# Who copies the transposed probabilities and the transposed input out of their bank: ScalarE or VectorE

## The chip, the core and the metric

One Trainium2 chip; the kernel runs on one of its cores. The metric is the device time of one execution in microseconds. The core's engines have queues of their own and run unsynchronized but for semaphores: TensorE (PE in the profile), VectorE (DVE), ScalarE (ACT), GpSimd (POOL), and SyncE (SP), which issues the DMAs. Each engine takes its instructions strictly in the order of its program. A wait stands in that order too: what is behind it waits as well. TensorE writes its results to PSUM, in eight banks, from which VectorE and ScalarE copy or compute them.

## The reference

Two sequences of 1024 tokens with 128 features pass through a feed-forward-like stack, one full attention, and the same stack again. Each stack has six layers, and each layer has a windowed attention with 16 heads and a gated feed-forward part:

```python
for i in range(DEPTH):
    x = attn_layer(shift_tokens(x), Wqkv[i], q_scale[i], k_scale[i], Wo[i]) + x
    x = ffn_layer(shift_tokens(x), ln_g[i], ln_b[i], W1[i], b1[i], W2[i], b2[i]) + x
```

`attn_layer` projects to q, k and v, gives q and k unit length per head with a scale, rotates them, and attends within windows of 32 tokens to the window itself and the one before:

```python
q = l2norm(q) * qs
k = l2norm(k) * ksc
q = q * cos * scale + rotate_half(q) * sin * scale
k = k * cos * inv + rotate_half(k) * sin * inv
sim = jnp.einsum('bhwie,bhwje->bhwij', bq, bk2) * QK_SCALE
sim = jnp.where(mask, -jnp.finfo(sim.dtype).max, sim)
attn = jax.nn.softmax(sim, -1)
out = jnp.einsum('bhwij,bhwje->bhwie', attn, bv2)
```

Around it stands x + 0.5 * stack(layernorm(x)), then x + attention(layernorm(x)), then x + 0.5 * stack(layernorm(x)).

## The kernel before

The tokens are 16 tiles of 128. The windowed attention of a layer is a software pipeline of slots: one slot is one tile (of 16) by one group of four heads (of four), 64 slots a layer. An iteration p (ITERS = 8) is two tiles, so eight slots j = 0 to 7; `slot_loop` runs the iterations 0 to 7 and a ninth, `last`, that only empties the pipeline. There are 12 layers, so 768 slots. In the code `g = j % 4` is the group and `par = j // 4` the tile of the iteration.

A slot j does a different stage of different work items, by fixed lags: the projection and squares of item j; the transposes of the rotated q and k of item j-3 (LAG_T); scores of j-4 (LAG_S); exponentials of j-5 (LAG_EXP); the transposes of the probabilities of j-6 (LAG_PT); the probability times value product of j-7 (LAG_AV). Semaphores link the engines, and each engine's order is written out by hand in its own `slots`:

- TensorE: projection `by_parts` (L380 to L382 into b_qk), probability product L430 (into b_out), value product L443 (into b_v), in g = 1 the transpose of the next tile's input L455, the two transposes of probabilities L458 (both into b_pt, in separate columns), four transposes of q and k L466, the mask product L481 and the scores L488 (b_s).
- ScalarE: square L615; logarithm L619 and norm L621 of the item before; four exponentials L634 with their accumulated sums; copy of values L644; in g = 1 the copy of the input XTF L651; the copy of probabilities PT L655; in g = 1 the rounded high part XTH L658; the copies of q and k L665 to L669.
- VectorE: rotation products L863 to L865; in g = 2 the low part XTL L868; in g = 0 the staging XST L876; in g = 2, from the second iteration on, the residual update L885 to L894, in j = 6 longer by the carried row L890 and L892; reciprocal of the sums L900; maximum L904 and bias L907; in the last iteration a `burst` of the coming feed-forward part's layer norm; sum of squares L911 and guard L915.
- GpSimd: scaling of the probabilities L338 behind the reciprocal; rotation sum L343; the norm on k L350.

In the last iteration the bursts take up to 11 steps a slot from the fourth slot on, and include the statistics (L753 to L780) and the normalized tiles XN (L792), which TensorE transposes (L375) after its last probability product. PT has two buffers, XTF three, PR four. The guard writes SSC for ScalarE's logarithm; the reciprocal waits for the exponentials (`exp_done`).

Of the kernel before, what the change touches and what calls it, by code (L numbers as in the profile page):

```python
# [13 lines left out]
ACT = mybir.ActivationFunctionType  # L14
AX = mybir.AxisListType

P = 128
# [19 lines left out]
LAG_T, LAG_S, LAG_EXP, LAG_PT, LAG_AV = 3, 4, 5, 6, 7  # L37
# [8 lines left out]
def build(nc, x, wq, wk, wv, wqkv, wvt, qk_rows, qk_swap_rows, wo, ln_g, ln_b, w1, b1, w2, b2,  # L46
          rope_cos, rope_sin, ident, masks, out):
    with ExitStack() as ctx:
        def sb(name, shape, dt=F32):
            return ctx.enter_context(nc.sbuf_tensor(name, shape, dt))  # L50

        def ps(name, shape=(P, 512)):
            return ctx.enter_context(nc.psum_tensor(name, list(shape), F32))
# [45 lines left out]
        XTF = sb("XTF", [P, 3, P])  # L99
# [17 lines left out]
        PT = sb("PT", [P, 2, 2, P])  # L117
# [29 lines left out]
        PTPS, OUTP = [ps(n) for n in ("b_pt", "b_out")]  # L147
        QKP, XTP = QK2[:, 0, :], PTPS[:, 2 * P:3 * P]
# [19 lines left out]
        probsT_done = sem("probsT_done"); av_done = sem("av_done")  # L168
# [4 lines left out]
        probsT_ready = sem("probsT_ready")  # L173
# [32 lines left out]
        def active(j, lag, first, last):  # L206
            return not (first and j < lag) and not (last and j >= lag)
# [386 lines left out]
        def _(act):  # L594
            A = nc.scalar.activation
# [9 lines left out]
            def slots(L, half, U, p, first, last):  # L605
                S, T = int(U * UNROLL), int(U * 2)
                XB = int(T + L + half)
                for j in range(UNROLL):
                    b = j % 2
                    g, par = j % GROUPS, j // GROUPS  # L610
                    if not last:
                        act.wait_ge(qk_done, S + j + 1)
                        if not (first and j < 2):
                            act.wait_ge(summed, S + (j - 1))
                        A(SQ[:, b, :], QK2[:, b, :], ACT.Square).then_inc(squared, 1)  # L615
                    if active(j, 1, first, last):
                        s = j - 1
                        act.wait_ge(rn_guard, S + (s + 1))
                        A(LNS[:, s % 2, :], SSC[:, s % 2, :], ACT.Ln).then_inc(rn_log, 1)  # L619
                        act.wait_ge(rn_log, S + (s + 1))  # L620
                        A(RN[:, s % UNROLL, :], LNS[:, s % 2, :], ACT.Exp, scale=-0.5).then_inc(rn_step, 1)  # L621
                    if first and j == 0:
                        act.wait_ge(wvo_done, int(L + 1))
                        for n, bank in enumerate((SA, PTPS)):
                            A(WVO[:, 0:2, 2 * n:2 * n + 2, :].rearrange("p i g c -> p g i c"), bank[:, :].rearrange("p (g i c) -> p g i c", g=2, i=2), ACT.Copy).then_inc(wvo_ready, 1)
                    if active(j, LAG_EXP, first, last):
                        s = j - LAG_EXP
                        act.wait_ge(bias_ready, S + (s + 1))
                        if not (first and s < 2):
                            act.wait_ge(probsT_done, S + (s - 1))  # L630
                        for hh in range(2):
                            for pr in range(2):
                                i = 2 * hh + pr
                                e = A(PR[:, s % 4, :, i, :], S2[:, hh, pr * KEYS:(pr + 1) * KEYS].rearrange("p (a b) -> p a b", a=2), ACT.Exp, bias=BIAS[:, s % 2, i:i + 1],  # L634
                                      scale=RN[:, s % UNROLL, 2 * pr + hh:2 * pr + hh + 1], accum_out=SUM[:, s % 2, i:i + 1])
                            e.then_inc(exp_done, 1)
                    if active(j, LAG_V, first, last):
                        s = j - LAG_V
                        w, spar = s % WINS, (s // GROUPS) % 2
                        act.wait_ge(v_done, S + (s + 1))  # L640
                        read = s - w - GROUPS + (GROUPS if w == WINS - 1 else 0)
                        if not (first and read <= 0):
                            act.wait_ge(av_done, S + read)
                        A(VR[:, spar * WINS + w, :], VPS[:, :], ACT.Copy).then_inc(v_ready, 1)  # L644
                    if active(j, LAG_PT, first, last):
                        s = j - LAG_PT
                        act.wait_ge(probsT_done, S + (s + 1))
                    nt = (2 * p + par + 1) % 3
                    if g == 1 and not last:
                        act.wait_ge(xT_done, XB + par + 2)  # L650
                        A(XTF[:, nt, :], XTP[:, :], ACT.Copy).then_inc(xT_full, 1)  # L651
                    if active(j, LAG_PT, first, last):
                        if not (first and s < 2):
                            act.wait_ge(av_done, S + (s - 1))
                        A(PT[:, s % 2, :, :], PTPS[:, 0:2 * P].rearrange("p (a b) -> p a b", a=2), ACT.Copy).then_inc(probsT_ready, 1)  # L655
                    if g == 1 and not last:
                        act.wait_ge(xT_full, XB + par + 2)
                        A(XTH[:, 1 - par, :], XTF[:, nt, :], ACT.Copy).then_inc(xT_high, 1)  # L658
                    if active(j, LAG_T, first, last):
                        s = j - LAG_T  # L660
                        sg, spar = s % GROUPS, (s // GROUPS) % 2
                        act.wait_ge(rotT_done, S + (s + 1))
                        if not (first and s < 2):
                            act.wait_ge(scores_done, S + (s - 1))
                        A(QT[:, s % 2, :, :], TPS_[:, 0:2 * P].rearrange("p (a b) -> p a b", a=2), ACT.Copy)  # L665
                        kps = TPS_[:, 2 * P:4 * P].rearrange("p (a b) -> p a b", a=2)
                        if spar:
                            A(KT[:, sg * 2:sg * 2 + 2, 0:WIN], kps[:, :, P - WIN:P], ACT.Copy, scale=KEEP[:, bass.ds(p + (s // UNROLL), 1)])
                        A(KT[:, sg * 2:sg * 2 + 2, WIN + spar * P:WIN + (spar + 1) * P], kps, ACT.Copy).then_inc(qkT_ready, 1)  # L669
# [55 lines left out]
            for half in range(2):  # L725
# [3 lines left out]
                for l in range(0, LAYERS):  # L729
                    L = half * LAYERS + l  # L730
# [5 lines left out]
        def _(dve):  # L736
# [99 lines left out]
            def slots(L, half, U, p, first, last, early=None):  # L836
                S, T = int(U * UNROLL), int(U * 2)
# [4 lines left out]
                def slot(j, burst):  # L842


                    b = j % 2
                    g, par = j % GROUPS, j // GROUPS
# [30 lines left out]
                    if active(j, LAG_AV, first, last) and (j - LAG_AV) % GROUPS == GROUPS - 1:  # L877

                        s = j - LAG_AV
                        tt = p * 2 + (s // GROUPS)  # L880
                        dve.wait_ge(av_done, S + (s + 1))
                        o = OUTP[:, 0:P].rearrange("p (a b) -> p a b", a=1)
                        xt = X[:, bass.ds(tt, 1), :]
                        odd = (s // GROUPS) % 2
                        dve.tensor_tensor(XSF[:, bass.ds(tt, 1), 0:DH], o[:, :, 0:DH], xt[:, :, 0:DH], ALU.add).then_inc(half_f, 1)  # L885
                        if odd:

                            cp = p + (s // UNROLL)
                            rows = slice(P - WIN, P)
                            dve.tensor_tensor(CARRY[rows, bass.ds(cp, 1), :], o[rows, :, DH:P], X[rows, bass.ds(tt, 1), DH:P], ALU.add).then_inc(carried, 1)  # L890
                            dve.wait_ge(carried, int(U * 2 + ((s // UNROLL) * 2 + 1)))
                            dve.tensor_scalar(CARRY[rows, bass.ds(cp, 1), :], CARRY[rows, bass.ds(cp, 1), :], KEEP[rows, bass.ds(cp, 1)], None, ALU.mult).then_inc(carried, 1)  # L892
                        dve.wait_ge(half_f, T + (s // GROUPS + 1))
                        dve.tensor_tensor(xt, o, xt, ALU.add).then_inc(x_tile, 1)  # L894
                    if active(j, LAG_EXP, first, last):
                        s = j - LAG_EXP
                        dve.wait_ge(exp_done, S2C + (2 * s + 2))
                        if not (first and s < 2):
                            dve.wait_ge(probs_ready, S + (s - 1))
                        dve.reciprocal(RSUM[:, s % 2, :], SUM[:, s % 2, :]).then_inc(recip_done, 1)  # L900
                    if active(j, LAG_S, first, last):
                        s = j - LAG_S
# [142 lines left out]
            for half in range(2):  # L1045
# [11 lines left out]
                for l in range(0, LAYERS):  # L1057
                    L = half * LAYERS + l
# [58 lines left out]
```

## Time and profile before

| | us |
|---|---|
| median of 3 runs | 4372.26 |
| lowest, highest | 4369.3, 4372.52 |
| profiled execution | 4371.82 |
| its span | 4370.0 |

| engine | busy us | share | instructions |
|---|---|---|---|
| TensorE, matmul | 3572.2 | 82% | 54769 |
| ScalarE | 3350.6 | 77% | 12696 |
| VectorE | 3041.0 | 70% | 8774 |
| GpSimd | 2074.6 | 47% | 2413 |

Busy time is an average over the span. Operations of one engine overlap at their ends: the length of a row is longer than the step to the next row's start, and where an engine is never idle it is the steps that add up. The three kinds of views used below are the page (shares, groups), the chain of waits (what followed on what, back from the end), and the timeline (each instruction with its start and length; in brackets the idle time before it and what ended it). The times of one layer stand for the 12 alike.

### The profile page before, as it was taken

The page shows a single profiled execution, that of the slowest core. Times are in us where ns is not written, and L with a number is a line of the kernel's source. Part 1 is how long each engine was busy: PE and PEld are TensorE (multiplying, and loading weights), DVE is VectorE, ACT ScalarE, POOL GpSimd, SP SyncE. Part 2 cuts the span into 40 slices and gives each one's busy share as a digit, 9 for nine tenths or more (in the row PEclk, how much of TensorE's full clock was granted, in tenths as well). Part 3 has the DMA queues.
Part 4 walks back from the last instruction along what each step waited for, and adds up shares of the span by engine and source line. Part 5 has one row for each costly group of instructions (what it writes and reads, how often), then busy time and mean ns, then how long its engine had stood idle before and what let it go on. Part 6 is the DMA issues. An engine that isn't in the chain of part 4 may idle for free.

```text
span 4370.0 us, 144733 instructions
## 1 busy us (share of the span) xinstructions
PE 3572.2 (82%) x54769; PEld 2155.5 (49%) x54769; DVE 3041.0 (70%) x8774; ACT 3350.6 (77%) x12696; POOL 2074.6 (47%) x2413
## 2 busy tenths in 40 slices
PE   4887887888788788788758887887887887887887
PEld 2554554555455455455534554554544554554554
DVE  6776776776777677677647776776776776776775
ACT  3995995996897698599328967985995995994995
POOL 4553553553554454455005544554553553553552
PEclk9998998999999999899889999999998998998998
DMA  2001001000000000000000000000001001001000
GB/s 74 4 5 31 4 5 31 4 5 16 19 4 14 21 5 14 21 5 5 16 5 18 5 14 21 4 14 21 4 5 31 4 5 31 4 5 31 4 5 27
DMA packets 101866, 61.20 MB, mean 14 GB/s; under 512 B 61750, under 2 KB 95154, under 8 KB 101170
## 3 DMA queue, kind: packets, MB, share of 16 engines
q1 hardware_dynamic: 101170, 51.93, 4.3%
q8 instruction: 435, 7.13, 0.7%
q14 instruction: 261, 2.14, 0.2%
HBM read 37.24 MB, written 1.05 MB: 9 GB/s over the span
## 4 chain that ended last, share of the span: by engine, by line
DVE 29%; ACT 29%; PE 19%; issue 15%; SPq 5%; DMA 2%; ACTq 0%; DVEq 0%; POOL 0%
ACT PR L634 20%; DVE SS L911 10%; PE b_s L488 8%; DVE b_s L904 6%; SPq L253 4%; PE b_s L481 4%; DVE SSC L915 4%; ACT LNS L619 3%; DMA XSA<-X 2%; ACT SQ L615 1%; ACT QT L665 1%; PE b_qk L517 1%; ACT KT L669 1%; PE b_out L430 1%; DVE LT L777 1%
## 5 line engine op out<-in xcount | busy, mean ns | idle before, releaser
L343 POOL TENSOR_TENSOR QKR<-QKC,QKS 128x512 f32<-128x512 f32 x768 | 988.3, 1287 | 487.8 <-DVE QKS L865 487.8
L634 ACT ACTIVATE PR<-b_s,BIAS,RN 128x64 f32<-128x64 f32 x3072 | 1188.7, 396 | 15.8 <-DVE BIAS L907 14.9
L338 POOL TENSOR_TENSOR PR<-PR,RSUM 128x256 f32<-128x256 f32 x768 | 470.6, 613 | 1462.6 <-DVE RSUM L900 1462.6
L443 PE MATMUL b_v<-WVO,XTF 128*32 128x512 f32 x6144 | 811.6, 600 | 14.7 <-ACT VR L644 14.7
L904 DVE TENSOR_REDUCE b_s<-b_s 128x4 f32<-128x256 f32 x768 | 332.2, 433 | 404.6 <-PE b_s L488 404.6
L634 ACT ACTIVATION_READ_ACCUMULATOR PR<-b_s,BIAS,RN 128x1 f32 x3072 | 608.1, 198 | 0.0
L615 ACT ACTIVATE SQ<-b_qk 128x512 f32<-128x512 f32 x768 | 464.3, 604 | 159.7 <-PE b_qk L382 137.0
L863 DVE TENSOR_TENSOR QKC<-b_qk,TABC 128x512 f32<-128x512 f32 x768 | 529.2, 689 | 23.0 <-ACT SQ L615 20.5
L430 PE MATMUL b_out<-VR,PT 128*32 128x128 f32 x12288 | 507.9, 284 | 30.2 <-ACT PT L655 23.3
L911 DVE TENSOR_REDUCE SS<-SQ 128x8 f32<-128x512 f32 x768 | 518.5, 675 | 0.0
L350 POOL TENSOR_TENSOR QKR<-QKR,RN 128x256 f32<-128x256 f32 x768 | 471.5, 614 | 0.0
L466 PE MATMUL b_t<-IDF,QKR 128*128 128x128 f32 x3072 | 462.9, 273 | 1.5 <-POOL QKR L350 1.5
L644 ACT ACTIVATE VR<-b_v 128x512 f32<-128x512 f32 x768 | 460.0, 599 | 0.0
L430 PEld LDWEIGHTS b_out<-VR,PT 128*32 128x32 f32 x12288 | 295.2, 111 | 297.8 <-issue 249.4
L900 DVE RECIPROCAL RSUM<-SUM 128x4 f32<-128x4 f32 x768 | 134.5, 175 | 410.8 <-ACT PR L634 410.4
L458 PEld LDWEIGHTS b_pt<-IDF,PR 128*128 128x128 f32 x1536 | 165.3, 142 | 488.0 <-issue 481.0
L380 PE MATMUL b_qk<-WQH,XTH 128*128 128x512 f32 x768 | 389.6, 507 | 6.6 <-DVE MASK L1044 4.9
L619 ACT ACTIVATE LNS<-SSC 128x8 f32<-128x8 f32 x768 | 160.3, 209 | 279.0 <-DVE SSC L915 247.2
L466 PEld LDWEIGHTS b_t<-IDF,QKR 128*128 128x128 f32 x3072 | 359.9, 142 | 27.1 <-POOL QKR L350 14.1
L488 PE MATMUL b_s<-KT,QT 64*32 64x64 f32 x24576 | 349.9, 222 | 0.0
L458 PE MATMUL b_pt<-IDF,PR 128*128 128x128 f32 x1536 | 332.4, 299 | 0.0
L481 PE MATMUL b_s<-MASK,IDB 128*128 128x128 bf16 x768 | 170.3, 225 | 189.9 <-ACT PR L634 181.8
(191 smaller groups left out, 6734.4 us busy)
## 6 DMA issues: line engine op xcount, KB each, us to landing
XSA<-X SPq DMA_DIRECT2D x56, 127.0 KB
SQ<-wqkv SPq DMA_DIRECT2D x13, 512.0 KB, 3.9
QKC<-wqkv SPq DMA_DIRECT2D x13, 512.0 KB, 4.5
WVT<-wvt SPq DMA_DIRECT2D x13, 512.0 KB, 5.1
WO<-wo SPq DMA_DIRECT2D x13, 512.0 KB, 6.3
XSF<-X SPq DMA_DIRECT2D x192, 31.8 KB
W<-w SPq DMA_DIRECT2D x12, 341.0 KB
W<-w SPq DMA_DIRECT2D x12, 128.0 KB
```

The lines of the kernel that those rows point to most:

```text
L343: pool.tensor_tensor(QKR[:, j % 4, :], QKC[:, j % 2, :], QKS[:, j % 2, :], ALU.add).then_inc(rot_added, 1)
L350: pool.tensor_tensor(kk, kk, RN[:, s % UNROLL, GH:].unsqueeze(2).to_broadcast([P, GH, DH]), ALU.mult).then_inc(rot_ready, 1)
L430: last_av = mm(OUTP[rows, 0:P], PT[:, s % 2, blk, rows], VR[:, ring, sg * P:(sg + 1) * P], start=(sg == 0 and blk == 0), stop=(sg == GROUP ...
L443: last_v = mm(VPS[i * WIN:(i + 1) * WIN, :], XTF[:, (2 * p + s // GROUPS) % 3, w * WIN:(w + 1) * WIN], WVO[:, i, :, :].rearrange("p a b -> ...
L458: last_pt = nc.tensor.transpose(PTPS[:, blk * P:(blk + 1) * P], PR[:, s % 4, blk, :, :].rearrange("p a b -> p (a b)"), IDF[:, :])
L466: last_t = nc.tensor.transpose(TPS_[:, i * P:(i + 1) * P], QKR[:, s % 4, i * P:(i + 1) * P], IDF[:, :])
L488: last_s = mm(S2[rows, hh, pr * KEYS:(pr + 1) * KEYS], QT[dims, s % 2, pr, rows], KT[dims, sg * 2 + pr, k0:k0 + KEYS], start=False, stop=T ...
L615: A(SQ[:, b, :], QK2[:, b, :], ACT.Square).then_inc(squared, 1)
L634: e = A(PR[:, s % 4, :, i, :], S2[:, hh, pr * KEYS:(pr + 1) * KEYS].rearrange("p (a b) -> p a b", a=2), ACT.Exp, bias=BIAS[:, s % 2, i:i + 1],
L863: dve.tensor_tensor(qc, raw, tab(TABC, 0, DH), ALU.mult)
L904: dve.tensor_reduce(S2[:, :, 2 * KEYS:2 * KEYS + 2], S2[:, :, 0:2 * KEYS].rearrange("p a (b c) -> p a b c", b=2), AX.X, ALU.max).then_inc( ...
L911: dve.tensor_reduce(SS[:, b, :], SQ[:, b, :].rearrange("p (h d) -> p h d", d=DH), AX.X, ALU.add).then_inc(summed, 1)
```

## The change

ScalarE's copies L651 and L655 go, with the waits ahead of them; ScalarE keeps XTH, which waits for XTF. VectorE gets both copies. They stand behind the rotation products and, in g = 0 and g = 2, also behind XST, XTL and the residual update, and ahead of the reciprocal. The semaphores counted up are the same. TensorE's, GpSimd's and SyncE's programs are unchanged. The lines of the changed kernel behind the edit on ScalarE are numbered ten lower up to VectorE's edit.

```diff
@@ scalar: slots
-                    if active(j, LAG_PT, first, last):
-                        s = j - LAG_PT
-                        act.wait_ge(probsT_done, S + (s + 1))
                     nt = (2 * p + par + 1) % 3
-                    if g == 1 and not last:
-                        act.wait_ge(xT_done, XB + par + 2)
-                        A(XTF[:, nt, :], XTP[:, :], ACT.Copy).then_inc(xT_full, 1)
-                    if active(j, LAG_PT, first, last):
-                        if not (first and s < 2):
-                            act.wait_ge(av_done, S + (s - 1))
-                        A(PT[:, s % 2, :, :], PTPS[:, 0:2 * P].rearrange("p (a b) -> p a b", a=2), ACT.Copy).then_inc(probsT_ready, 1)
                     if g == 1 and not last:
                         act.wait_ge(xT_full, XB + par + 2)
                         A(XTH[:, 1 - par, :], XTF[:, nt, :], ACT.Copy).then_inc(xT_high, 1)
@@ vector: slot
                         dve.tensor_tensor(xt, o, xt, ALU.add).then_inc(x_tile, 1)
+                    if active(j, LAG_PT, first, last):
+                        dve.wait_ge(probsT_done, S + (j - LAG_PT + 1))
+                    if g == 1 and not last:
+                        dve.wait_ge(xT_done, int(T + L + half) + par + 2)
+                        dve.tensor_copy(XTF[:, (2 * p + par + 1) % 3, :], XTP[:, :]).then_inc(xT_full, 1)
+                    if active(j, LAG_PT, first, last):
+                        s = j - LAG_PT
+                        if not (first and s < 2):
+                            dve.wait_ge(av_done, S + (s - 1))
+                        dve.tensor_copy(PT[:, s % 2, :, :], PTPS[:, 0:2 * P].rearrange("p (a b) -> p a b", a=2)).then_inc(probsT_ready, 1)
                     if active(j, LAG_EXP, first, last):
                         s = j - LAG_EXP
                         dve.wait_ge(exp_done, S2C + (2 * s + 2))
```

VectorE in a slot j = 6, from the rotation products to the guard, before:

```order
163 L863 TENSOR_TENSOR QKC<-b_qk,TABC 128x512
164 L864 TENSOR_TENSOR QKS<-b_qk,TABS 128x8x32
165 L865 TENSOR_TENSOR QKS<-b_qk,TABS 128x8x32
166 L868 TENSOR_TENSOR XTL<-XTF,XTH 128x128
167 L885 TENSOR_TENSOR XSF<-b_out,X 128x64
168 L890 TENSOR_TENSOR CARRY<-b_out,X 32x64
169 L892 TENSOR_SCALAR CARRY<-CARRY,KEEP 32x64
170 L894 TENSOR_TENSOR X<-b_out,X 128x128
171 L900 RECIPROCAL RSUM<-SUM 128x4
172 L904 TENSOR_REDUCE b_s<-b_s 128x2x2
```

The same stretch of VectorE in the changed kernel:

```order
178 L858 TENSOR_TENSOR XTL<-XTF,XTH 128x128
179 L875 TENSOR_TENSOR XSF<-b_out,X 128x64
180 L880 TENSOR_TENSOR CARRY<-b_out,X 32x64
181 L882 TENSOR_SCALAR CARRY<-CARRY,KEEP 32x64
182 L884 TENSOR_TENSOR X<-b_out,X 128x128
183 L894 COPY PT<-b_pt 128x256
184 L900 RECIPROCAL RSUM<-SUM 128x4
185 L904 TENSOR_REDUCE b_s<-b_s 128x2x2
```

The copy of the probabilities (PT) has come between the residual update and the reciprocal; nothing else has changed places.

ScalarE in a slot j = 1, behind the exponentials, before:

```order
66 L644 ACTIVATE VR<-b_v 128x512
67 L651 ACTIVATE XTF<-b_pt 128x128
68 L655 ACTIVATE PT<-b_pt 128x256
69 L658 ACTIVATE XTH<-XTF 128x128
70 L665 ACTIVATE QT<-b_t 128x256
71 L668 ACTIVATE KT<-b_t,KEEP 128x2x32
72 L669 ACTIVATE KT<-b_t 128x2x128
73 L615 ACTIVATE SQ<-b_qk 128x512
```

The same stretch of ScalarE in the changed kernel:

```order
61 L644 ACTIVATE VR<-b_v 128x512
62 L648 ACTIVATE XTH<-XTF 128x128
63 L655 ACTIVATE QT<-b_t 128x256
64 L658 ACTIVATE KT<-b_t,KEEP 128x2x32
65 L659 ACTIVATE KT<-b_t 128x2x128
66 L615 ACTIVATE SQ<-b_qk 128x512
```

Two copies are gone between the values and XTH.

VectorE at the end of a layer's last iteration, before:

```order
659 L900 RECIPROCAL RSUM<-SUM 128x4
660 L777 TENSOR_TENSOR LT<-LT,LV 128x12
661 L780 SCALAR_TENSOR_TENSOR RSTD<-LT,RSTD 128x12
662 L792 TENSOR_SCALAR XN<-XSF,MV,RSTD 128x128 x8
663 L885 TENSOR_TENSOR XSF<-b_out,X 128x64
```

The same stretch in the changed kernel:

```order
737 L894 COPY PT<-b_pt 128x256
738 L900 RECIPROCAL RSUM<-SUM 128x4
739 L767 TENSOR_TENSOR LT<-LT,LV 128x12
740 L770 SCALAR_TENSOR_TENSOR RSTD<-LT,RSTD 128x12
741 L782 TENSOR_SCALAR XN<-XSF,MV,RSTD 128x128 x8
742 L894 COPY PT<-b_pt 128x256
743 L875 TENSOR_TENSOR XSF<-b_out,X 128x64
```

The last copy of probabilities stands behind the burst with its eight normalizations; the one before it stands ahead of the reciprocal.

## Rows read from the trace of the kernel before

**Rows 1.** The page: TensorE's and ScalarE's busy time, and the chain's shares.

```profile
PE 3572.2 (82%) x54769; PEld 2155.5 (49%) x54769; DVE 3041.0 (70%) x8774; ACT 3350.6 (77%) x12696; POOL 2074.6 (47%) x2413
...
DVE 29%; ACT 29%; PE 19%; issue 15%; SPq 5%; DMA 2%; ACTq 0%; DVEq 0%; POOL 0%
```

**Rows 2.** Chain of waits, 561 to 570: start us, length us, what.

```profile
561.15 0.23 PE b_s L481
...
561.89 0.44 DVE b_s L904
...
562.44 0.69 DVE SS L911
...
563.15 0.18 DVE SSC L915
...
565.40 0.23 PE b_s L481
...
570.01 0.23 PE b_s L481
```

**Rows 3.** Groups by form: count, busy us, mean ns, idle before and releaser.

```profile
L655 ACT ACTIVATE PT<-b_pt 128x256 f32<-128x256 f32 x768 | 305.8, 398 | 21.5 <-PE b_pt L458 21.5
```

**Rows 4.** Timeline, VectorE at a layer's start: start, length, instruction.

```profile
408.65 0.68 DVE L850 COPY WVO<-b_s 128x512 f32<-128x512 f32 x1
409.25 0.68 DVE L850 COPY WVO<-b_out 128x512 f32<-128x512 f32 x1
```

**Rows 5.** Timeline, slot j = 1, VectorE's, then TensorE's.

```profile
577.05 0.41 DVE L864 TENSOR_TENSOR QKS<-b_qk,TABS 128x256 f32<-128x256 f32 x1
577.38 0.41 DVE L865 TENSOR_TENSOR QKS<-b_qk,TABS 128x256 f32<-128x256 f32 x1
578.50 0.18 DVE L900 RECIPROCAL RSUM<-SUM 128x4 f32<-128x4 f32 x1 [0.70 <-ACT PR L634]
...
577.31 0.38 PE L458 MATMUL b_pt<-IDF,PR 128*128 128x128 f32 x2
```

**Rows 6.** Timeline, slot j = 2, VectorE's, then GpSimd's.

```profile
580.86 0.69 DVE L863 TENSOR_TENSOR QKC<-b_qk,TABC 128x512 f32<-128x512 f32 x1 [0.17 <-ACT SQ L615]
...
582.79 0.17 DVE L900 RECIPROCAL RSUM<-SUM 128x4 f32<-128x4 f32 x1
...
584.77 0.17 DVE L915 TENSOR_SCALAR SSC<-SS 128x8 f32<-128x8 f32 x1
...
583.60 1.29 POOL L343 TENSOR_TENSOR QKR<-QKC,QKS 128x512 f32<-128x512 f32 x1
```

**Rows 7.** Timeline, slot j = 6: the update's end, reciprocal, maximum, GpSimd's sum, guard.

```profile
565.59 0.29 DVE L894 TENSOR_TENSOR X<-b_out,X 128x128 f32<-128x128 f32 x1
...
565.80 0.17 DVE L900 RECIPROCAL RSUM<-SUM 128x4 f32<-128x4 f32 x1
...
566.15 0.43 DVE L904 TENSOR_REDUCE b_s<-b_s 128x4 f32<-128x256 f32 x1 [0.18 <-PE b_s L488]
...
566.62 1.29 POOL L343 TENSOR_TENSOR QKR<-QKC,QKS 128x512 f32<-128x512 f32 x1
...
567.40 0.53 DVE L915 TENSOR_SCALAR SSC<-SS 128x8 f32<-128x8 f32 x1
```

**Rows 8.** Timeline, an early slot of a layer: GpSimd's weight split and a guard.

```profile
414.48 1.66 POOL L332 TENSOR_TENSOR W1L<-W,W1H 128x682 fp32r<-128x682 f32 x1
...
415.18 0.98 DVE L915 TENSOR_SCALAR SSC<-SS 128x8 f32<-128x8 f32 x1
```

**Rows 9.** Timeline, end of a layer's last iteration: VectorE, TensorE, ScalarE.

```profile
691.54 2.14 DVE L792 TENSOR_SCALAR XN<-XSF,MV,RSTD 128x128 f32<-128x128 f32 x8
...
691.92 0.69 PE L458 MATMUL b_pt<-IDF,PR 128*128 128x128 f32 x2
693.08 1.08 PE L430 MATMUL b_out<-VR,PT 128*32 128x128 f32 x16 [0.47 <-ACT PT L655]
...
692.64 0.38 ACT L655 ACTIVATE PT<-b_pt 128x256 f32<-128x256 f32 x1 [1.79 <-PE b_pt L458]
```

## The prediction

> **What bounds the kernel now.** I read the page first, for which engine could be the bound: all four compute engines are busy, TensorE most at 82%, and none is full; the chain that ended last spreads over VectorE, ScalarE and TensorE [rows 1]. So the bound is not an engine but a ring that passes through several. The chain of waits shows the ring, one turn a slot [rows 2]: the scores end on TensorE, VectorE takes their maximum (L904), sums the squares of the next projection (L911) and guards the sums (L915); ScalarE then makes the logarithm, the norm and four exponentials, and the next mask product L481 waits for the last of them. From one L481 to the next, 561.15 to 565.40, it is 4.25 us. The next turn, 565.40 to 570.01, takes 4.61 us. The copies that the change moves (L655, L651) don't stand in the ring's rows of a regular slot. So taking them off ScalarE buys nothing by itself; what counts is where they land on VectorE, and what the timeline of VectorE shows is idle there.
>
> I number the eight slots of an iteration j = 0 to 7 as the code does. The long turn is the slot j = 6, in which VectorE has the most to do: the low part of the input, the four operations of the residual update, and the usual rest.
>
> **What is removed.** ScalarE loses L655 in 768 slots, 305.8 us of busy time at 398 ns each [rows 3], and L651 in 192. The guard's result is what releases ScalarE's logarithm in the ring, so this time is taken from an engine that waits or keeps just abreast: worth nothing in regular slots. In one place ScalarE is late today. In slot j = 2 VectorE waits 0.17 us for ScalarE's square before the first rotation product (L863) [rows 6]; the two copies lie ahead of that square on ScalarE in the slot before. Without them this wait can shrink by all of 0.17 us or by nothing (if TensorE's projection is as late). I take all of it, since the two copies that go occupied more than that; the other end is kept for the range, at 84 x 0.17 = 14 us, one j = 2 in each of the seven later iterations of 12 layers.
>
> **What is added, and its size.** VectorE has no copy of 128 x 256 out of a bank in the trace of before. The nearest row is its own copy of 128 x 512 out of a bank, L850: 0.68 us long, and the next one starts 0.60 us behind it [rows 4]. The rotation product over 128 x 256 gives the step that I use for L655's successor: L864 starts at 577.05, L865, of the same width, at 577.38, and each is 0.41 us long [rows 5], so one such operation takes 0.33 us of VectorE's queue. For the 128 x 128 copy I take the step behind L894, a 128 x 128 operation that reads a bank: 565.59 to 565.80, 0.21 us [rows 7]. The bounds are: not below half of the 0.60 us step, 0.30 us, and not above the full length of 0.41 us.
>
> **Where the added work hides.** In a regular slot the reciprocal L900 waits for the exponentials. In j = 1, which gets both copies (so does j = 5), the last product starts at 577.38 and the next operation could start at about 577.71; the reciprocal starts at 578.50 after 0.70 us of idle time that ended with ScalarE. The two copies need 0.21 + 0.33 = 0.54 us. The transposes that they read start at 577.31 and end at 577.69 [rows 5], before VectorE is free. So they fit with some 0.2 us to spare, and slots with one copy fit more easily. The slots j = 0, 1, 3, 4, 5 and 7 cost nothing. If this cover were gone, each 0.1 us would cost 576 x 0.1 = 58 us.
>
> **Where it doesn't hide: slot j = 6.** VectorE comes from the update L894 straight to the reciprocal, 565.59 then 565.80, and only 0.18 us of idle time stand before the maximum at 566.15 [rows 7]. The copy goes between L894 and L900, so the reciprocal starts 0.33 us later. What hangs on that is first GpSimd: the reciprocal releases its scaling of the probabilities (L338), behind which its rotation sum L343 stands in order. L343 starts at 566.62 and ends 1.29 us later, at 567.91. The guard L915 starts at 567.40, but is 0.53 us long instead of the usual 0.17 and ends at 567.93, with L343. This is a gate: the guard doesn't get through before GpSimd's operation is over. It shows at another place as well: at 415.18 a guard takes 0.98 us and ends at 416.16, and GpSimd's L332 of 414.48 ends at 416.14 [rows 8]. So the guard of j = 6 isn't set by the maximum, whose 0.18 us of slack would swallow half of the copy; it moves by all of the reciprocal's delay. Price: 84 x 0.33 = 27.7 us.
>
> The Trainium skill says the like, in "GPSIMD Engine Reference", section Specifications: GpSimd's interfaces to SBUF are shared with VectorE, and clash with its two-port modes and with operations of two SBUF inputs. The guard is a single-source operation within SBUF. The pair of ends at 416.16 and 416.14 [rows 8] agrees with that page; if the page's rule didn't reach the guard, the rival without the gate, below, would hold.
>
> **Slot j = 2** has the shorter update. The reciprocal starts at 582.79, L343 at 583.60 and ends at 584.89, and the guard ends at 584.94 [rows 6]: it is at the gate's edge already. The copy brings 0.33 us and the earlier square gives back 0.17, so the reciprocal starts 0.16 us later, L343 ends at 585.05, and with the 0.02 us seen in j = 6 the guard ends at 585.07, 0.13 us later. Price: 84 x 0.13 = 10.9 us.
>
> **The tail of each layer.** In the last iteration VectorE's slots carry bursts of layer-norm work, and the last burst, with eight normalizations XN, starts them at 691.54 and ends at 693.68 [rows 9]. The last transposes of probabilities run from 691.92, ScalarE copies them at 692.64, done at 693.02, and TensorE's last probability product starts at 693.08. In the changed order VectorE reaches this copy only behind its burst, so it ends at about 693.68 + 0.41 = 694.09. TensorE waits 1.07 us longer, and the feature transposes of the feed-forward part stand behind it in order. Nothing late hides it: the XN that these need are ready at 693.68 at the latest. The bounds are 0.9 (a copy that overlaps the burst's end, and a shorter product) and 1.1 us. Price: 12 x 1.05 = 12.6 us.
>
> **The sum.** 27.7 + 10.9 + 12.6 = 51.2 us on the profiled execution's own 4371.82 us gives 4423.0; that execution stands within 0.5 us of the median of the three runs, so I say 4423 us, 1.2% slower.
>
> **The rivals.**
> - No gate: the guard of j = 6 owes its 0.53 us to something that doesn't move with the reciprocal. Then the maximum moves only from 566.15 to about 566.23 (the reciprocal at 566.13 and a step of 0.1 us behind it), 84 x 0.08 = 7 us, j = 2 costs nothing, and the tail stays: 4372 + 7 + 13 = 4392 us. The two pairs of ends that agree within 0.02 us speak against it. Chance 0.10.
> - The copy costs its full length of 0.41 us in the queue, being fenced by semaphores on both sides. Then j = 6 costs 84 x 0.41 = 34.4 us, j = 2 costs 84 x 0.21 = 17.6 us with the square's relief (0.41 less 0.17 less the 0.03 us that the guard still had) and 84 x 0.38 = 32 us without it, and the tail 12.6: 4436 us, or 4451 us with no relief. Against it: L900 starts 0.21 us after L894, which is 0.29 us long, though a wait stands between them. The Trainium skill has a rule on this side, "VectorE: DVE Perf Modes", section The DRAIN you can't avoid: the next operation does not start until the pipeline is empty, with or without semaphores, though one that is not held starts earlier. In these rows the starts overlap the ends before. Chance 0.14.
> - VectorE waits for the transposes, the wait that takes ScalarE's place: queued behind it are the reciprocal, the maximum and the guard. It decides once TensorE's transposes come more than 0.2 us later than in rows 5, in j = 1 and 5. At 0.25 us lost in those 192 slots, it adds 48 us: 4471 us. Chance 0.08.
> - ScalarE is the bound after all, at 77% busy with 29% of the chain: then each slot gives back up to the 0.398 us of its copy, 768 x 0.398 = 306 us, and the time is 4066 us, faster than before. It would decide if the logarithm followed ScalarE's square rather than VectorE's guard; the chain shows the guard ahead of it. Chance 0.03.
> - The change does nothing that can be seen: the shifts in j = 6 are swallowed, and in j = 2 the earlier square pays for the copy: about 4372 to 4380 us. It needs slack where the rows show none. Chance 0.04.
>
> **Numbers.** The forecast has 0.61. The range goes from 4390, which takes in the case without the gate, to 4445, which takes in the full-length copy with the square's relief and the forecast's own sum without that relief (4437); together some 0.84. Differences below about 0.2% can't be told from no change here, so faster by more than that is 0.03, within it 0.04, slower 0.93.
>
> **What would show each step.** In the trace of after: the regular turn of the ring still 4.25 us, with VectorE's copy starting right behind the products (or the 128 x 128 copy) and the reciprocal still released by ScalarE; the new copy 0.41 us long with a step of 0.33; the turn of j = 6 at 4.61 + 0.33 = 4.94 us, its guard still ending with GpSimd's rotation sum; the turn of j = 2 near 4.38 us; the last probability product of a layer about 1.05 us later after the burst. The prediction is wrong if regular turns are not 4.25 us, above all if VectorE sits waiting for TensorE's transposes there, or if the guard of j = 6 parts from the end of GpSimd's sum.

## The result and the profile after

| | before | after |
|---|---|---|
| median us | 4370.78 (4 runs, 4367.76 to 4372.52) | 4426.6 (4 runs, 4425.97 to 4427.48) |
| span of the profiled execution | 4370.0 | 4424.2 |

The ratio is 1.0129, with a 95% interval of 1.0111 to 1.0146: 1.3% slower. The prediction was 4423 us, 1.2% slower.

The page of the changed kernel answers to [rows 1]:

```profile
PE 3581.5 (81%) x54769; PEld 2159.8 (49%) x54769; DVE 3357.0 (76%) x9734; ACT 3130.7 (71%) x11736; POOL 2074.4 (47%) x2413
...
DVE 36%; ACT 26%; PE 19%; issue 11%; SPq 5%; DMA 2%; ACTq 0%; DVEq 0%; POOL 0%
```

VectorE took over 316 us of busy time and ScalarE lost 220 us, for 54 us of span. Neither engine became full. The chain has moved 7 points towards VectorE.

The groups of the changed kernel, by form, give the new copy, the guard, and the reciprocal (busy us, mean ns, idle time before and its releaser):

```profile
L894 DVE COPY PT<-b_pt 128x256 f32<-128x256 f32 x768 | 318.1, 414 | 5.1 <-PE b_pt L458 4.2
L915 DVE TENSOR_SCALAR SSC<-SS 128x8 f32<-128x8 f32 x768 | 226.7, 295 | 26.4
L900 DVE RECIPROCAL RSUM<-SUM 128x4 f32<-128x4 f32 x768 | 134.7, 175 | 184.1 <-ACT PR L634 171.2
```

The copy is 414 ns long and waits for TensorE's transposes for 4.2 us in all: the new wait costs next to nothing. The guard alone became 34 us longer in sum; in the kernel before its group was:

```profile
L915 DVE TENSOR_SCALAR SSC<-SS 128x8 f32<-128x8 f32 x768 | 192.6, 251 | 26.4
```

In a slot j = 1 of the changed kernel, VectorE's timeline (start, length, instruction, idle time before it):

```profile
585.57 0.41 DVE L855 TENSOR_TENSOR QKS<-b_qk,TABS 128x256 f32<-128x256 f32 x1
585.91 0.29 DVE L889 COPY XTF<-b_pt 128x128 f32<-128x128 f32 x1
586.12 0.41 DVE L894 COPY PT<-b_pt 128x256 f32<-128x256 f32 x1
586.68 0.18 DVE L900 RECIPROCAL RSUM<-SUM 128x4 f32<-128x4 f32 x1 [0.15 <-ACT PR L634]
```

This answers to [rows 5]. Both copies are in, and 0.15 of the 0.70 us of idle time is left before a reciprocal that ScalarE still releases. In a slot j = 6 (VectorE, then GpSimd), which answers to [rows 7]:

```profile
573.45 0.29 DVE L884 TENSOR_TENSOR X<-b_out,X 128x128 f32<-128x128 f32 x1
573.65 0.41 DVE L894 COPY PT<-b_pt 128x256 f32<-128x256 f32 x1
573.98 0.17 DVE L900 RECIPROCAL RSUM<-SUM 128x4 f32<-128x4 f32 x1
574.07 0.40 DVE L904 TENSOR_REDUCE b_s<-b_s 128x4 f32<-128x256 f32 x1
...
575.29 0.83 DVE L915 TENSOR_SCALAR SSC<-SS 128x8 f32<-128x8 f32 x1
...
574.80 1.29 POOL L343 TENSOR_TENSOR QKR<-QKC,QKS 128x512 f32<-128x512 f32 x1
```

The reciprocal starts 0.33 us behind the copy. GpSimd's sum ends at 576.09, and the guard, started at 575.29, ends with it at 576.12. In all 84 slots j = 6 of the seven later iterations, in this kernel and in the one before, the guard ends 0.03 us behind the end of L343. The maximum has lost its idle time and comes only a few hundredths late.

In a slot j = 2, which answers to [rows 6], the wait for ScalarE's square is gone, and the guard is 0.31 us long instead of 0.17:

```profile
588.88 0.69 DVE L853 TENSOR_TENSOR QKC<-b_qk,TABC 128x512 f32<-128x512 f32 x1
...
591.14 0.17 DVE L900 RECIPROCAL RSUM<-SUM 128x4 f32<-128x4 f32 x1
...
592.96 0.31 DVE L915 TENSOR_SCALAR SSC<-SS 128x8 f32<-128x8 f32 x1
```

The end of a layer's last iteration (VectorE, then TensorE) answers to [rows 9]:

```profile
699.49 0.18 DVE L900 RECIPROCAL RSUM<-SUM 128x4 f32<-128x4 f32 x1 [0.32 <-ACT PR L634]
...
700.43 2.14 DVE L782 TENSOR_SCALAR XN<-XSF,MV,RSTD 128x128 f32<-128x128 f32 x8
702.48 0.42 DVE L894 COPY PT<-b_pt 128x256 f32<-128x256 f32 x1
...
699.23 1.08 PE L430 MATMUL b_out<-VR,PT 128*32 128x128 f32 x16 [0.52 <-DVE PT L894]
700.42 0.69 PE L458 MATMUL b_pt<-IDF,PR 128*128 128x128 f32 x2
702.96 1.08 PE L430 MATMUL b_out<-VR,PT 128*32 128x128 f32 x16 [1.85 <-DVE PT L894]
```

To [rows 9] belong the last reciprocal and the product ahead of the last one, in the kernel before:

```profile
690.61 0.18 DVE L900 RECIPROCAL RSUM<-SUM 128x4 f32<-128x4 f32 x1 [0.82 <-ACT PR L634]
...
690.90 1.08 PE L430 MATMUL b_out<-VR,PT 128*32 128x128 f32 x16 [1.83 <-ACT PT L655]
```

From the last reciprocal to the last probability product it was 693.08 - 690.61 = 2.47 us before; now it is 3.47 us.

The turns below are the distances between the starts of neighbouring L911 (the sum of squares), a mean over the seven later iterations of the 12 layers: 84 turns each, 72 for the turn into 0. A delay of a guard shows in the turn that follows its slot, so j = 6 is read from the turns into 6 and 7 together. The fill is from a layer's first L911 to its ninth, the steady part the 55 turns behind that, the tail from the last reciprocal to the start of the last residual update. "Reduction guard" stands for two kernels of the experiments below, which keep the floor of 1e-24.

| us | fill | steady | turns into 2 and 3 | turns into 6 and 7 | tail |
|---|---|---|---|---|---|
| before | 30.56 | 236.60 | 8.52 | 8.87 | 3.62 |
| after | 30.68 | 239.85 | 8.66 | 9.19 | 4.61 |
| reduction guard, before | 29.04 | 234.02 | 8.51 | 8.51 | 3.43 |
| reduction guard, after | 29.04 | 234.30 | 8.51 | 8.55 | 4.61 |

From before to after: 84 x 0.32 = 27 us in j = 6, 84 x 0.14 = 12 us in j = 2, 12 x 0.99 = 12 us in the tails. These are 51 of the span's 54 us; the rest lies in differences of 0.1 us a layer each in the fill and in the feed-forward part.

These last differences go with TensorE's granted clock. Worked out from the mean granted clock of each stretch, it was at its upper level (2.4 GHz) throughout the steady part, in every layer of every run. In the fill, the tail and the feed-forward part it stood at the lower one (1.2 GHz) for some of the time, and within one kernel not for the same time in each layer. In the kernel before, the fill took 30.2 us in the five layers where the clock was low for 5 to 6 us of it, and 30.8 to 31.0 us in the six where it was low for about 10 us. The feed-forward part, up to the next layer's first L911, took 59.7 to 60.0 us in five layers with 22 us of low clock and 60.6 to 61.1 us in five with 26 to 27 us. The tails show it too. Two of one kernel (the one below with the reciprocal ahead of L894 alone; window, length, busy times of TensorE, its weight loads, VectorE, ScalarE and GpSimd, granted clock, DMA):

```profile
691.36:694.97 3.62, 2.85 (x35) 1.62 (x36) 3.00 (x11) 0.62 (x2) 0.61 (x1) 0.50 0.00 0
1380.21:1383.20 2.99, 2.23 (x35) 1.32 (x36) 2.92 (x11) 0.62 (x2) 0.61 (x1) 0.77 0.00 0
```

What puts a layer into one group or the other stays open. So some microseconds outside the steady part differ between any two kernels, and the turns are the surer measure.

### The profile page after: what moved, and what is told of

Read it like the earlier page. It is cut to its first block, busy times and chain, and to the rows that moved or that the text cites. A ratio compares the mean times of both kernels' runs of the same rounds, so it can differ in the third digit from the quotient of the medians.

```text
span 4424.2 us, 144733 instructions
## 1 busy us (share of the span) xinstructions
PE 3581.5 (81%) x54769; PEld 2159.8 (49%) x54769; DVE 3357.0 (76%) x9734; ACT 3130.7 (71%) x11736; POOL 2074.4 (47%) x2413
## 3 DMA queue, kind: packets, MB, share of 16 engines
HBM read 37.24 MB, written 1.05 MB: 9 GB/s over the span
## 4 chain that ended last, share of the span: by engine, by line
DVE 36%; ACT 26%; PE 19%; issue 11%; SPq 5%; DMA 2%; ACTq 0%; DVEq 0%; POOL 0%
ACT PR L634 20%; DVE SS L911 10%; PE b_s L488 7%; DVE b_s L904 7%; DVE SSC L915 4%; SPq L253 4%; PE b_s L481 3%; ACT LNS L619 3%; DMA XSA<-X 2%; DVE QKC L853 2%; ACT SQ L615 1%; PE b_qk L380 1%; PE b_qk L517 1%; DVE QKS L854 1%; DVE QKS L855 1%
## 5 line engine op out<-in xcount | busy, mean ns | idle before, releaser
L343 POOL TENSOR_TENSOR QKR<-QKC,QKS 128x512 f32<-128x512 f32 x768 | 987.5, 1286 | 489.3 <-DVE QKS L855 489.3
L338 POOL TENSOR_TENSOR PR<-PR,RSUM 128x256 f32<-128x256 f32 x768 | 470.7, 613 | 1503.5 <-DVE RSUM L900 1503.5
L911 DVE TENSOR_REDUCE SS<-SQ 128x8 f32<-128x512 f32 x768 | 518.3, 675 | 0.0
L350 POOL TENSOR_TENSOR QKR<-QKR,RN 128x256 f32<-128x256 f32 x768 | 472.1, 615 | 0.0
L466 PEld LDWEIGHTS b_t<-IDF,QKR 128*128 128x128 f32 x3072 | 359.6, 142 | 28.9 <-issue 17.3
L894 DVE COPY PT<-b_pt 128x256 f32<-128x256 f32 x768 | 318.1, 414 | 5.1 <-PE b_pt L458 4.2
```

Source lines behind the costliest of these rows:

```text
L343: pool.tensor_tensor(QKR[:, j % 4, :], QKC[:, j % 2, :], QKS[:, j % 2, :], ALU.add).then_inc(rot_added, 1)
L350: pool.tensor_tensor(kk, kk, RN[:, s % UNROLL, GH:].unsqueeze(2).to_broadcast([P, GH, DH]), ALU.mult).then_inc(rot_ready, 1)
L466: last_t = nc.tensor.transpose(TPS_[:, i * P:(i + 1) * P], QKR[:, s % 4, i * P:(i + 1) * P], IDF[:, :])
L911: dve.tensor_reduce(SS[:, b, :], SQ[:, b, :].rearrange("p (h d) -> p h d", d=DH), AX.X, ALU.add).then_inc(summed, 1)
```

## The experiments

The edits are shown shortened; the semaphore waits of a copy move with it.

**The copy of the input alone.** The theory: a copy costs only where it stands ahead of the reciprocal without idle time there.

```diff
 ScalarE
-  A(XTF[:, nt, :], XTP[:, :], ACT.Copy).then_inc(xT_full, 1)
 VectorE, ahead of the reciprocal
+  if g == 1 and not last:
+      dve.tensor_copy(XTF[:, (2 * p + par + 1) % 3, :], XTP[:, :]).then_inc(xT_full, 1)
```

> The kernel before, with the copy of the input (XTF, 192 times) alone moved to VectorE behind the rotation products; the probabilities stay on ScalarE. Theory (only what stands ahead of the reciprocal in j = 2 and j = 6 costs, and this copy stands in j = 1 and 5, in idle time): the time of before, 4371 us within 4 us. Rival (any copy on VectorE costs its step of 0.21 us, wherever it stands): 192 x 0.21 = 40 us more, 4411 us. Rival (ScalarE is a bound, and 192 x 0.16 us of its queue come back): 30 us less, 4341 us.

4370.7 us beside 4370.0 us: ratio 1.0001 (0.9992 to 1.001). The 192 copies are free, and ScalarE's time gives nothing back. The rivals fall that count this copy's 0.21 us on VectorE (4411 us) or its time on ScalarE (4341 us) wherever it stands.

**The copies behind the reciprocal.** VectorE does the same work ahead of the maximum, in another order.

```diff
+  reciprocal (L900)
   copy XTF, copy PT
-  reciprocal (L900)
```

> The changed kernel with both copies put behind the reciprocal instead of ahead of it; VectorE has the same work. Theory (the guard of j = 6 and of j = 2 waits for the end of GpSimd's rotation sum, which hangs on the reciprocal): the 40 us of the slots come back and only the tails' 14 us stay, 4385 us, the guard of j = 6 is back at about 0.5 us. Rival without the gate (VectorE's amount of work ahead of the maximum decides): that amount is the same as in the changed kernel, so 4427 us stays.

4389.4 us, ratio 1.0042 (1.0028 to 1.0056). The steady part is 236.55 us, that of before, and in a slot j = 6 the guard is back at 0.49 us, though the copy of 0.39 us stands ahead of the maximum all the same (VectorE):

```profile
571.71 0.17 DVE L890 RECIPROCAL RSUM<-SUM 128x4 f32<-128x4 f32 x1
571.79 0.39 DVE L900 COPY PT<-b_pt 128x256 f32<-128x256 f32 x1
572.10 0.42 DVE L904 TENSOR_REDUCE b_s<-b_s 128x4 f32<-128x256 f32 x1
...
573.35 0.49 DVE L915 TENSOR_SCALAR SSC<-SS 128x8 f32<-128x8 f32 x1
```

So it isn't VectorE's amount of work but what waits behind the reciprocal. The tail stays, 4.81 us.

**The tail's copy on ScalarE**, 12 of 768.

```diff
 ScalarE
+  if last and j == 5: PT copied here
 VectorE
-  if active(j, LAG_PT, first, last):
+  if active(j, LAG_PT, first, last) and not (last and j == 5):
```

> The changed kernel with the last copy of probabilities of each layer (12 of 768) left on ScalarE. Theory (the copy waits there behind VectorE's burst of normalizations, about 1.1 us a layer): 4426.6 - 13 = 4413 us, and the wait of TensorE's last probability product back at about 0.5 us. Rival (something else late in the tail, the feature transposes waiting for the normalizations, takes its place): 4426 us.

4402.4 us, 24 us less than the changed kernel and not the 13 expected. The tail is 3.19 us, 1.42 less than in the changed kernel and 0.43 less than before. The rows show why it goes beyond undoing (VectorE, then TensorE):

```profile
698.00 0.18 DVE L905 RECIPROCAL RSUM<-SUM 128x4 f32<-128x4 f32 x1 [0.49 <-ACT PR L634]
...
697.56 1.08 PE L430 MATMUL b_out<-VR,PT 128*32 128x128 f32 x16 [1.10 <-DVE PT L899]
698.92 0.69 PE L458 MATMUL b_pt<-IDF,PR 128*128 128x128 f32 x2 [0.28 <-POOL PR L338]
700.08 1.08 PE L430 MATMUL b_out<-VR,PT 128*32 128x128 f32 x16 [0.47 <-ACT PT L650]
```

The last copy but one is on VectorE, which has it done before the exponentials end, so its product starts 0.44 us ahead of the reciprocal. TensorE is so early that its last transposes wait for GpSimd alone, and start 0.92 us behind the reciprocal. In the kernel before, ScalarE copied behind the exponentials: the product started at 690.90, 0.29 us behind the reciprocal, and TensorE came to the transposes only 1.31 us behind it. The changed kernel has this gain too (700.42 beside 699.49), but its last copy behind the burst hides it. At the same low clock the tail is 3.23 us instead of 3.62, in ten layers; the other two ran at the upper clock, 2.99 us.

The tails make 17 of the 24 us. Of the other 7 us, 4 are in the fill, which took its shorter 30.2 us in nine layers and in two of the changed kernel, and 2 in the feed-forward part: the clock's groups again.

**The copy of j = 6 on ScalarE**, 84 of 768.

```diff
 ScalarE
+  if not first and not last and j == 6: PT copied here
 VectorE
+  ... and not (not first and not last and j == 6):
```

> The changed kernel with the copy of probabilities of slot j = 6 of the seven later iterations (84 of 768) left on ScalarE. Theory (j = 6 alone carries about 27 of the 54 us): 4427 - 27 = 4400 us, turn of j = 6 back at 4.61 us, j = 2 unchanged at 4.39 us. Rival (the loss is spread over all slots with a copy): 84 of 768 copies are 11% of it, 4421 us.

4393.9 us. The steady part falls by 2.38 us a layer, 28.6 us in all; the turns into 6 and 7 are 4.26 and 4.61, and the turn into 3 stays at 4.40. The loss sits in this slot as expected, and not in proportion to the copies. Of the 33 us measured, some 4 are elsewhere, 3 of them in the feed-forward part, whose length goes with the clock as above.

**The guard as a reduction, in the kernel before.** This tests the wait on GpSimd itself. The edit leaves out the floor of 1e-24.

```diff
-  dve.tensor_scalar(SSC[:, b, :], SS[:, b, :], 1e-24, None, ALU.max)
+  dve.tensor_reduce(SSC[:, b, :], SS[:, b, :].rearrange("p (h o) -> p h o", o=1), AX.X, ALU.max)
```

> The kernel before, with the guard L915 (maximum of the sums with 1e-24, a single-source operation within SBUF) written as a reduction over an axis of length one, so the floor of 1e-24 is left out; nothing else changes. Theory (the guard of j = 6 waits for GpSimd's L343 because of the kind of operation that it is, and a reduction doesn't): the guard takes 0.17 to 0.2 us everywhere, the turn of j = 6 falls from 4.61 to 4.25 us, 84 x 0.36 = 30 us less, 4341 us. Rival (the 0.53 us come from something else, a wait on ScalarE or the operands, or a reduction waits for GpSimd as well): 4371 us.

4308.5 us, ratio 0.9858 (0.9844 to 0.9871). All 768 guards are 160 to 164 ns long, and the turn of j = 6 is 4.24 us. My 30 us were too small. The turns into 6 and 7 give 32 us, and the other turns, 0.01 us shorter with this guard, bring the steady part to 38 us. The fill is 1.5 us a layer shorter: the guards of the first slots no longer wait for GpSimd's weight split [rows 8], and the eight of the first iteration take 1.3 us together instead of 3.9. Among layers of the clock's short group it is 28.9 us beside 30.2, so some 0.3 of the 1.5 us go with the clock. So do the tail's 0.4 us: four tails take 3.61 us as before, and the eight that ran partly at the upper clock 2.99 us.

**The same with the floor kept**, on both kernels. The sums stand in pairs with a constant 1e-24, and the reduction takes the larger one.

```diff
-  SS = sb("SS", [P, 2, 2 * GH])
+  SS = sb("SS", [P, 2, 2 * GH, 2])
+  dve.memset(SS[:, :, :, :], 1e-24)
-  dve.tensor_reduce(SS[:, b, :], SQ ...
+  dve.tensor_reduce(SS[:, b, :, 0], SQ ...
-  dve.tensor_scalar(SSC[:, b, :], SS[:, b, :], 1e-24, None, ALU.max)
+  dve.tensor_reduce(SSC[:, b, :], SS[:, b, :, :], AX.X, ALU.max)
```

> The kernel before, with the guard as a reduction over pairs (sum, 1e-24), where the second of each pair is written once at the start, so that the floor is kept. Theory (only the kind of operation matters for the wait on GpSimd): as with the reduction without the floor, 4309 us, turn of every slot 4.24 us. Rival (leaving out the floor was what gained): 4371 us.

4321.1 us, ratio 0.9884 (0.9871 to 0.9898). It is faster than before by 50 us, some 12 us short of the run without the floor. The guard is 0.17 us instead of 0.16, which makes the steady parts 7 us longer in all; the rest is in the tails and the feed-forward part, where the clock differed.

> The changed kernel with the guard as a reduction over pairs (sum, 1e-24), the floor kept. Theory (the 39 us of the slots are the guard waiting for GpSimd's rotation sum, which the copy pushes back by way of the reciprocal): with no such wait the copies cost only the 0.04 us by which the maximum of j = 6 comes later, 84 x 0.04 = 3 us, and the tails' 12 us: 4309 + 15 = 4324 us, the turn of j = 6 at 4.3 us. Rival (VectorE's amount of work is what costs): the same 55 us as with the other guard, 4364 us.

4338.2 us: the change now costs 17 us, not 56. The steady part is only 0.28 us a layer longer than with the same guard before, 3 us in all; the other 14 us are the tails. In its slot j = 6 the guard doesn't care for GpSimd any more (VectorE, then GpSimd):

```profile
459.76 0.41 DVE L894 COPY PT<-b_pt 128x256 f32<-128x256 f32 x1
460.09 0.17 DVE L900 RECIPROCAL RSUM<-SUM 128x4 f32<-128x4 f32 x1
...
461.40 0.17 DVE L915 TENSOR_REDUCE SSC<-SS 128x8 f32<-128x16 f32 x1
...
460.91 1.29 POOL L343 TENSOR_TENSOR QKR<-QKC,QKS 128x512 f32<-128x512 f32 x1
```

The reciprocal is as late as in the changed kernel, GpSimd's sum runs until 462.20, and the guard is through at 461.57.

> The same as the kernel before this one, with the last copy of probabilities of each layer left on ScalarE. Theory: the tail's wait goes, as in the run that left that copy on ScalarE with the old guard (1.4 us a layer): 4324 - 17 = 4307 us, level with the kernel before with that guard (4309), so no copy that sits on VectorE costs anything. Rival: a cost of the 948 copies stays, over 4320 us.

4320.6 us, beside 4321.1 us for the kernel before with this guard. With the gate and the tail's order out of the way, 948 of the 960 moved copies stand on VectorE at no cost in sum, and bring nothing either. The steady part is 0.33 us a layer longer, by the later maximum of j = 6, and the tail 0.21 us shorter. My 4307 us were too low by about as much as the guard with the floor was slower than the one without.

**The reciprocal of j = 6 earlier, in the kernel before.** First ahead of L892, the multiplication of the carried row.

```diff
   carried row, sum (L890)
+  reciprocal
   carried row, multiplied (L892)
   residual update (L894)
-  reciprocal
```

> The kernel before, with the reciprocal of slot j = 6 (84 of 768) moved ahead of the last two operations of the residual update, L892 and L894. VectorE has the same work ahead of the maximum. Theory (the reciprocal releases GpSimd's L338 and L343, and the guard waits for the end of L343): the reciprocal comes about 0.4 us earlier, the guard falls back to about 0.2 us, and the turn of j = 6 from 4.61 to about 4.3 us: 84 x 0.33 = 28 us less, 4343 us. Rival without the gate: 4371 us.

4387.9 us, ratio 1.0038 (1.0025 to 1.0052): slower, where I had expected 28 us less. The rows of a slot j = 6 (VectorE, then GpSimd) show the miss:

```profile
569.36 0.18 DVE L846 RECIPROCAL RSUM<-SUM 128x4 f32<-128x4 f32 x1
569.57 0.71 DVE L900 TENSOR_SCALAR CARRY<-CARRY,KEEP 32x64 f32<-32x64 f32 x1
...
571.77 0.30 DVE L919 TENSOR_SCALAR SSC<-SS 128x8 f32<-128x8 f32 x1
...
569.62 0.61 POOL L338 TENSOR_TENSOR PR<-PR,RSUM 128x256 f32<-128x256 f32 x1 [1.82 <-DVE RSUM L846]
```

The guard did gain, 0.30 us instead of 0.53; it is past GpSimd's sum and ends with the operation behind that, L350 (571.43 to 572.04). But the multiplication (0.25 us otherwise) is the same kind of operation as the guard, and now stands right behind the reciprocal that sets GpSimd off: it ended at 570.28, with GpSimd's L338 at 570.23. In all 84 slots it took 0.71 us. The turn into 7 fell from 4.61 to 4.39 us, and the turn into 6 rose from 4.25 to 4.64 us. I had freed one operation from the gate and put another into it.

So the reciprocal went ahead of L894 alone, which reads a bank and one tensor of SBUF.

```diff
   carried row, multiplied (L892)
+  reciprocal
   residual update (L894)
-  reciprocal
```

> The kernel before with its old guard, and with the reciprocal of slot j = 6 ahead of L894 alone, the last operation of the update; L892, a single-source operation within SBUF, stays ahead of it, so that no such operation but the guard comes behind the reciprocal. Theory (the wait on GpSimd hits operations of that kind, which is why the reciprocal ahead of L892 lost): the reciprocal 0.2 us earlier, the guard of j = 6 at 0.33 instead of 0.53 us: 84 x 0.2 = 17 us less, 4353 us. Rival (any early reciprocal disturbs the update): 4371 us or more.

4350.6 us, ratio 0.9954 (0.994 to 0.9967); the turn of j = 6 is 4.42 us and its guard 0.34 us. The theory's number was 4353 us, with the old guard and no work removed: 16 us are in the turns into 6 and 7, and 4 us in tails at the upper clock.

**All of it together**: copies behind the reciprocal, the reciprocal ahead of L892, the tail's copy on ScalarE.

> The changed kernel with its copies behind the reciprocal, the reciprocal of slot j = 6 ahead of L892 and L894 of the update, and the last copy of a layer on ScalarE. VectorE has the copies, but nothing that GpSimd or TensorE waits for stands behind them. Theory: none of the 54 us of the change is left and the 28 us of the early reciprocal come on top, but in j = 6 VectorE now has more ahead of the maximum than the 0.18 us that it had to spare, so that some 0.1 to 0.2 us of that turn stays: 4350 to 4360 us. Rival (VectorE's added work costs by its amount): above 4371 us.

4404.7 us, ratio 1.0079 (1.0066 to 1.0092): a miss, 45 us above what I had expected, and on the rival's side. The turn into 6 is 4.98 us: the multiplication is caught by L338 again (0.71 us), and VectorE had the copy to do ahead of the maximum besides. It was written before the early reciprocal's result was known and has the same fault, so it can't tell the theory from the rival.

## Why the prediction was right

- **The ring and its regular turn.** Right: 4.25 to 4.26 us in seven of the eight turns before, and in five after. Taking copies off ScalarE brought nothing; moving the input's copy alone left the time where it was.
- **The size of the copy.** Right: 0.41 us long, the next start 0.33 us later (573.65 to 573.98); the 128 x 128 copy 0.29 us long with a step of 0.21 us. The rival with the full length in the queue falls. The Trainium skill, in "VectorE: DVE Perf Modes", The DRAIN you can't avoid, has the next operation wait for an empty pipeline, but lets one that is not held start earlier; these rows, where the semaphore waits were already met, show the latter.
- **The cover in regular slots.** Right: 0.15 us left in j = 1, where some 0.2 had been forecast. VectorE waited 4.2 us in all for transposes, so the rival of that wait falls.
- **j = 6 and the gate.** Right in its mechanism and its size: 0.32 us for the 0.33 forecast, 27 us in all. It was read from two pairs of ends that agreed; now the experiments stand behind it. Order alone gives the loss back (copies behind the reciprocal), the kind of the guard alone removes it (with that guard the change costs 0.28 us a layer in the steady part, not 3.25), and two kernels moved the gate by moving the reciprocal. The rival without the gate, 4392 us, falls. The Trainium skill's statement in "GPSIMD Engine Reference", Specifications, that GpSimd's interfaces to SBUF are shared with VectorE and clash with its two-port modes and its operations of two SBUF inputs, agrees as far as these rows go, which don't show the mode of an operation: the guard and the row's multiplication waited (0.83 and 0.71 us), the reduction over the same numbers did not (0.17 us).
- **j = 2.** Right: 0.14 us for the 0.13 forecast, and the wait for the square was gone altogether.
- **The tail.** Right in mechanism, 0.99 us for 1.05. What I had not seen is that the copy before it gains: with only the last one back on ScalarE the tail is 0.43 us shorter than before, 0.39 of it at the same clock.
- **The sum.** 51.2 us forecast, 54.2 us in the spans. The three terms measured 51 us. The 3 us missing are in the fill and the feed-forward part, which the forecast put at nothing; their length goes with the granted clock, and why that differs from layer to layer stays open.

## What to carry to other kernels

In a ring over several engines an operation costs by its place and not by its length: 192 copies in idle time cost nothing, and 84 of 0.33 us ahead of a result that another engine waits for cost 27 us. Put new work behind the instruction that releases others, and follow that release for more than one step: here it ran to GpSimd and came back to VectorE with no semaphore between them. And where an operation on a ring is as small as this guard, try another form of it: the reduction with its floor gained 50 us, nearly as much as the change had lost. Moving single operations past each other asks for the same care: an operation of the guard's kind behind the early reciprocal lost more than the guard gained.

## What the runs showed of the hardware

A VectorE operation with one source, from SBUF to SBUF in fp32, took 0.83 and 0.71 us instead of 0.17 and 0.25 when a GpSimd operation was under way or started within 0.05 us, and ended within 0.06 us of its end. One with two sources in SBUF did so too: L777 (LT from LT and LV) took 2.2 us instead of 0.16 in 11 places of the kernel before, and ended 0.02 us behind GpSimd's weight split L320. A reduction of 8 values out of SBUF, the maximum out of a bank and the copy out of a bank didn't. I had expected the guard alone to be struck; that the multiplication was too cost the early reciprocal all its gain. The guards in the fill of each layer, which I had not counted, lost another 1.2 us a layer, some 15 us in all.
